# Cross-attention: how the 257th token's values reach the output

**Profile.** The page is one execution under the profiler, slowest core; times in us unless marked ns, Lnnn a source line. Parts: engine busy times, 40 slices in busy tenths (PEclk is TensorE's granted clock), DMA queues, the critical chain, the costliest instruction groups (busy, mean ns, idle before and its releaser), DMA issues. The chain is left out here.

```text
span 2419.7 us, 43455 instructions
## 1 busy us (share of the span) xinstructions
PE 2308.3 (95%) x13811; PEld 1987.4 (82%) x13811; DVE 1542.6 (64%) x4000; ACT 1155.1 (48%) x2259; POOL 1120.8 (46%) x960
## 2 busy tenths in 40 slices
PE   6999999999999999999999999889999999868997
PEld 5888878888888888888888888778888888657996
DVE  6555566666666666666666666664544767766764
ACT  4333345555555555555555555543333344315664
POOL 3444446566665666666666656500000111225775
PEclk9999999999999999999999999989999999968999
DMA  4533342222222222222222222455553000714665
GB/s 146 162 117 123 113 142 76 81 91 91 79 79 79 92 92 79 79 79 87 91 84 79 79 81 94 157 161 152 139 144 96 10 2 10 278 70 89 117 113 84
DMA packets 213019, 242.77 MB, mean 100 GB/s; under 512 B 11472, under 2 KB 163024, under 8 KB 211664
## 3 DMA queue, kind: packets, MB, share of 16 engines
q1 hardware_dynamic: 202640, 217.65, 28.2%
q0 software_dynamic: 10304, 24.12, 5.7%
HBM read 153.46 MB, written 88.28 MB: 100 GB/s over the span
## 5 line engine op out<-in xcount | busy, mean ns | idle before, releaser
L941 DVE TENSOR_REDUCE a_k_ms<-a_k_sq 128x4 f32<-128x512 f32 x512 | 344.1, 683 | 128.8 <-ACT a_k_sq L873 122.7
L873 ACT ACTIVATE a_k_sq<-a_ps_keys 128x512 f32<-128x512 f32 x516 | 307.4, 596 | 248.1 <-PE a_ps_keys L23 204.3
L21 PE MATMUL a_ps_keys<-keys_wk_hi,a_ctx_t_hi 128*128 128x512 f32 x1024 | 408.8, 399 | 0.0
L22 PE MATMUL a_ps_keys<-keys_wk_lo,a_ctx_t_hi 128*128 128x512 f32 x1024 | 403.7, 394 | 0.0
L23 PE MATMUL a_ps_keys<-keys_wk_hi,a_ctx_t_lo 128*128 128x512 f32 x1024 | 403.2, 394 | 0.0
L1099 POOL TENSOR_TENSOR a_k_rstd<-a_k_var,all_minus_half 128x16 f32<-128x16 f32 x128 | 371.7, 2904 | 10.4
L23 PEld LDWEIGHTS a_ps_keys<-keys_wk_hi,a_ctx_t_lo 128*128 128x128 f32 x1024 | 192.2, 188 | 45.1
L21 PEld LDWEIGHTS a_ps_keys<-keys_wk_hi,a_ctx_t_hi 128*128 128x128 f32 x1024 | 192.9, 188 | 41.3 <-ACT a_k_sq L873 0.6
L22 PEld LDWEIGHTS a_ps_keys<-keys_wk_lo,a_ctx_t_hi 128*128 128x128 f32 x1024 | 192.5, 188 | 38.9
L885 ACT ACTIVATE kept_x_res<-a_ps_turn 128x512 f32<-128x512 f32 x128 | 74.8, 584 | 237.3 <-PE a_ps_turn L846 237.3
L999 DVE TENSOR_TENSOR a_turned_parts<-a_ps_scores,a_turned_parts 16x256 fp32r<-16x256 f32 x64 | 26.5, 414 | 245.9 <-ACT a_turned_parts L890 245.9
(11 more groups left out here) (339 smaller groups left out, 6665.8 us busy)
## 6 DMA issues: line engine op xcount, KB each, us to landing
scores_scratch<-q_staged SPq DMA_DIRECT2D x64, 512.0 KB, 4.5
values_scratch<-kept_x_res SPq DMA_DIRECT2D x64, 512.0 KB, 3.0
ahead_u_in<-values_scratch SPq DMA_DIRECT2D x64, 512.0 KB, 5.1
keys_early<-scores_scratch SPq DMA_DIRECT2D x32, 512.0 KB, 3.3
a_q_in<-scores_scratch SPq DMA_DIRECT2D x32, 512.0 KB, 3.4
a_rows_in<-in_ctx_rows SPq DMA_DIRECT2D x64, 256.0 KB, 3.2
all_raw<-in_experts SPq DMA_DIRECT2D x8, 1473.5 KB, 11.6
keys_early<-in_ctx_t SPq DMA_DIRECT2D x32, 258.0 KB, 3.5
```

Source lines behind the costliest of these rows:

```text
L21: pe.matmul(out, left_hi, right_hi, start=first, stop=False)
L22: pe.matmul(out, left_hi, right_lo, start=False, stop=False)
L873: act.activation(k_sq[place][:, :], ps_keys[place][:, :], ACT.Square, scale=float(P) ** -0.5).then_inc(keys_squared, 1)
L941: dve.tensor_reduce(out, k_sq[place][:, :].rearrange("p (h d) -> p h d", h=4), AX_X, ALU.add).then_inc(keys_summed, 1)
```

**Starting point.**

| | before |
|---|---|
| median time | 2420.48 us |
| the profiled execution | 2421.46 us, span 2419.7 us |
| TensorE products busy | 2308.3 us (95%) |
| VectorE busy | 1542.6 us (64%) |
| ScalarE busy | 1155.1 us (48%) |
| GpSimd busy | 1120.8 us (46%) |
| mean granted TensorE clock | 0.978 of full speed |

**Computes.**

```python
q = (layernorm(x) @ Wq).reshape(B, Sq, H, D)     # B 64, Sq 32, H 16, D 128
k = (ctx @ Wk).reshape(B, Skv, H, D)             # Skv 257, context width 256
v = (ctx @ Wv).reshape(B, Skv, H, D)
q = rmsnorm(q, gq)
k = rmsnorm(k, gk)
scores = jnp.einsum('bqhd,bkhd->bhqk', q, k) * scale
attn = jax.nn.softmax(scores, axis=-1)
out = jnp.einsum('bhqk,bkhd->bqhd', attn, v)
x = x + out.reshape(B, Sq, H * D) @ Wo
```

**Change tried.** The last token's term is left out of TensorE's products. For each batch VectorE writes its probabilities 128 wide for each of four groups of heads, and TensorE turns each group, four transposes for one. The result has the probability of (head, query) in each column, the same in all 128 partitions; ScalarE copies it to `last_probs`. With the context on the partitions, the term is then a column times that row, and VectorE multiplies and adds while it takes each half out of `ps_turn`, in place of ScalarE's two copies. GpSimd picks the batch's column of the context from `last_columns`, which is loaded once. The three small loads per batch, the scratch `last_parts`, the signs and the clearing of the parts go.

```diff
@@ sync
                 def load_rows(i, k):
                     if within(i, k - 2):
                         sp.wait_ge(rows_lo, 2 * i + k - 1)
-                        sp.wait_ge(out_ready, CC * (2 * i + k - 1))
...
-                    for r in range(ROLES):
-                        sp.dma_start(row_parts[k % 2][r:P:Q, :].bitcast(F32),
-                                     last_parts[b, r:r + 1, :].to_broadcast([HG, C])).then_inc(row_parts_in[k % 2], 16)
...
+                sp.dma_start(last_columns[:, :, :], last_t.rearrange("(c p) b -> p c b", p=P)
+                             ).then_inc(last_columns_in, 16)
@@ tensor
-                    pe.transpose(ps_keys[0][:, 0:P], last_wide[:, :],
-                                 ident[:, :]).then_inc(last_prob_turned, 1)
+                    for g in range(HG):
+                        done = pe.transpose(ps_keys[0][:, g * P:(g + 1) * P], last_wide[:, g, :], ident[:, :])
+                    done.then_inc(last_prob_turned, 1)
...
-                    pe.wait_ge(row_parts_in[k % 2], 16 * ROLES * (i + k // 2 + 1))
+                    pe.wait_ge(last_probs_spread, b + 1)
                     for c in range(CC):
                         for t in range(ST):
-                            three_products(pe, ps_turn[c][:, :], [w[:, t, c * P:(c + 1) * P] for w in rows_hl],
-                                           [w[:, t, :] for w in probs_hl], t == 0, False)
-                        if c == 0:
-                            pe.wait_ge(parts_made, HG * b + HG)
-                        pe.matmul(ps_turn[c][:, :], row_parts[k % 2][:, c * P:(c + 1) * P], prob_parts[:, :],
-                                  start=False, stop=True).then_inc(out_ready, 1)
+                            done = three_products(pe, ps_turn[c][:, :], [w[:, t, c * P:(c + 1) * P] for w in rows_hl],
+                                                  [w[:, t, :] for w in probs_hl], t == 0, t == ST - 1)
+                        done.then_inc(out_ready, 1)
@@ scalar
-                    if within(i, k - 1):
-                        out_copy(i, k - 1, 1)
...
                     act.wait_ge(last_prob_turned, b + 1)
-                    act.activation(last_signed[:, :], ps_keys[0][:, 0:P], ACT.Copy,
-                                   scale=prob_sign[:, 0:1]).then_inc(last_prob_signed, 1)
+                    if within(i, k - 1):
+                        act.wait_ge(out_copied, CC * b)
+                    act.activation(last_probs[:, :], ps_keys[0][:, :], ACT.Copy).then_inc(last_probs_spread, 1)
...
-                    out_copy(i, k, 0)
@@ vector
+                def add_last(i, k):
+                    b = 2 * i + k
+                    if within(i, k - 2):
+                        dve.wait_ge(stored[k % 2], 16 * (i + k // 2))
+                    dve.wait_ge(last_column_ready, b + 1)
+                    dve.wait_ge(last_probs_spread, b + 1)
+                    for c in range(CC):
+                        dve.wait_ge(out_ready, CC * b + c + 1)
+                        dve.scalar_tensor_tensor(out_sb[k % 2][:, c, :], last_probs[:, :],
+                                                 last_column[k % 2][:, c:c + 1], ps_turn[c][:, :], ALU.mult,
+                                                 ALU.add).then_inc(out_copied, 1)
...
                     if within(i, k - 1):
-                        dve.wait_ge(out_ready, CC * b)
+                        add_last(i, k - 1)
                     dve.wait_ge(turned_hi, b + 2)
...
-                    dve.tensor_copy(last_wide[:, :].rearrange("p (g q) -> p g q", g=HG),
-                                    probs[:, :, L:S].to_broadcast([P, HG, Q])).then_inc(last_widened, 1)
+                    dve.tensor_copy(last_wide[:, :, :], probs[:, :, L:S].to_broadcast([P, HG, P])).then_inc(last_widened, 1)
...
-                    place_last(i, k)
@@ gpsimd
+                        pool.wait_ge(out_copied, CC * (2 * i + k - 1))
+                    if isinstance(i, int) and 2 * i + k == 0:
+                        pool.wait_ge(last_columns_in, 16)
+                    pool.tensor_copy(last_column[k % 2][:, :].unsqueeze(2),
+                                     last_columns[:, :, bass.ds(2 * i + k, 1)]).then_inc(last_column_ready, 1)
```

More of the change, by code:

```diff
@@ L536, in _, with attend @@
                 each_block(pool, block_of)
-def attend(nc, ctx_t, ctx_rows, ctx_last, last_parts, wk_hl, last_hl, early, ctx_t_ahead, queries_stored,
+def attend(nc, ctx_t, ctx_rows, last_t, wk_hl, last_hl, early, ctx_t_ahead, queries_stored,
            scores_scratch, values_scratch, wv, wv_hl, u_in, wo_ahead, stored, room, ident, minus_half, eps):
@@ L560, in attend @@
     SPARE = SP2
-    ROLES = 3
     FIRST = 8
@@ L580, in attend @@
         rows_hl = mem.pair("rows", [P, ST, C])
-        row_parts = [mem.sbuf(f"row_parts{i}", [P, C], F32R) for i in range(2)]
-        last_rows_hl = mem.pair("last_rows", [B, C])
         q_in = [early_places(CC * H * Q).rearrange("p (c n) -> p c n", c=CC), mem.sbuf("q_in1", [P, CC, H * Q])]
@@ L600, in attend @@
         probs_hl = mem.pair("probs", [P, ST, H * Q])
[L601 to L605, removed]
+        last_wide = mem.sbuf("last_wide", [P, HG, P])
+        last_probs = mem.sbuf("last_probs", [P, H * Q])
+        last_columns = mem.sbuf("last_columns", [P, CC, B])
+        last_column = [mem.sbuf(f"last_column{i}", [P, CC]) for i in range(2)]
         spread = mem.sbuf("spread", [P, HG, P], F32R)
@@ L609, in attend @@
         out_sb = [places(CC * H * Q).rearrange("p (c n) -> p c n", c=CC) for i in range(2)]
-        last_rows = places(C)[0:B, :]
         spread_f32 = places(HG * P).rearrange("p (g n) -> p g n", g=HG)
@@ L625, in attend @@
         rows_lo = mem.sem("rows_lo")
[L626 to L631, removed]
+        last_columns_in = mem.sem("last_columns_in")
+        last_column_ready = mem.sem("last_column_ready")
         q_hi = mem.sem("q_hi")
@@ L638, in attend @@
         keys_root = mem.sem("keys_root")
-        roles_drawn = mem.sem("roles_drawn")
-        roles_half = mem.sem("roles_half")
-        roles_made = mem.sem("roles_made")
         parts_cleared = mem.sem("parts_cleared")
@@ L653, in attend @@
         last_prob_turned = mem.sem("last_prob_turned")
-        last_prob_signed = mem.sem("last_prob_signed")
-        parts_made = mem.sem("parts_made")
+        last_probs_spread = mem.sem("last_probs_spread")
         factor_last = mem.sem("factor_last")
@@ L727, in _ @@
                 load_q(0, 0)
-                sp.dma_start(last_rows[:, :], ctx_last.rearrange("b a c -> b (a c)")).then_inc(last_rows_in, 16)
+                sp.dma_start(last_columns[:, :, :], last_t.rearrange("(c p) b -> p c b", p=P)
+                             ).then_inc(last_columns_in, 16)
                 load_q(0, 1)
                 load_ctx_t(0, 2)
[L731 to L735, removed]
                 load_rows(0, 0)
@@ L879, in squares @@
                             square(unit(i, k, u), u % 2, False)
[L881 to L885, removed]
                 def one(i, k):
@@ L900, in one @@
                     squares(i, k + 1, range(1, 2))
-                    if within(i, k - 1):
-                        act.wait_ge(last_prob_turned, b)
                     for g in range(HG):
@@ L924, in _ @@
                 squares(0, 0, range(TURN_AT))
-                act.wait_ge(parts_cleared, 2)
+                act.wait_ge(parts_cleared, 1)
                 act.wait_ge(turned, 1)
@@ L933, in _ @@
                 squares(0, 0, range(LAST_AT, UNITS))
-                act.wait_ge(roles_made, 1)
                 by_pairs(act, one, 1)
-                out_copy(B // 2 - 1, 1, 1)
             @block.vector
@@ L1035, in _ @@
                 ctx_t_high(0, 0)
[L1036 to L1043, removed]
                 for n in range(KN):
@@ L1056, in _ @@
                 q_high(0, 0)
[L1057 to L1065, removed]
+                first_sums(range(2, TURN_AT))
+                dve.wait_ge(parts_cleared, 1)
                 dve.wait_ge(turned_hi, 1)
@@ L1072, in _ @@
                 by_pairs(dve, one, 1)
+                add_last(B // 2 - 1, 1)
             @block.gpsimd
@@ L1116, in _ @@
                 ctx_t_low(0, 0)
-                pool.memset(prob_parts[:, :].bitcast(F32), 0.0).then_inc(parts_cleared, 1)
-                for r in row_parts:
-                    pool.memset(r[:, :].bitcast(F32), 0.0).then_inc(row_cleared, 1)
                 pool.memset(turned_parts[:, :].bitcast(F32), 0.0).then_inc(parts_cleared, 1)
@@ L2658, in perceiver_layer @@
     x_rows = nc.dram_tensor("x_rows", (B * Q, M), F32).ap()
-    last_parts = nc.dram_tensor("last_parts", (B, 3, C), F32).ap()
     with ExitStack() as stack:
@@ L2687, in perceiver_layer @@
                     wo_places = [x_res[:, TILES - 4 * (i + 1):TILES - 4 * i, :] for i in range(2)]
-                    attend(nc, a["ctx_t"], a["ctx_rows"], a["ctx_last"], last_parts, wk_hl, last_hl, early, ctx_t_ahead,
```

(3 more changed lines are left out.)

**Forecast.** TensorE's gapless issue was taken to bound the stage: 0.13 us less per batch, 8 to 9 us over 64 batches, less 3 us of waiting, about -6, rounded to -5.5. Forecast 2415.0 us, range 2409.0 to 2422.0.

**After the run.** Change in run time: -0.35%.

The kernel takes 2412.23 us (median of 14 runs, 2407.84 to 2414.89) where the one before takes 2419.93 us beside it (14 runs, 2414.92 to 2423.89). The ratio is 0.9965, 95% interval 0.9958 to 0.9973: 6.5 to 10 us faster.

The account below looks back on a forecast made before the run.

Parts of the forecast that it names:

- the products: Two 512-column TensorE products from the signed parts go, 2 x 0.23 = 0.46 us of TensorE less per batch.
- the start of the stage: Before the loop over batches: some clearing and one round trip go, worth under 1 us.
- the transposes: Three more TensorE transposes per batch, about 0.11 us each, add 0.33 us.
- the wait at the turn: Between batches, VectorE's add delays its low-half write of the turned factors; TensorE waits 0.05 us per batch, 3 us in all.
- The rest of the removed work: Three small loads, four small VectorE writes and two ScalarE copies out per batch lie off TensorE's path.
- the deadline: TensorE wants VectorE's low-half write at +1.39 us from the factor transpose; the write would end near +1.35 to +1.45.
- The risk named: Add takes 0.9 us with handover, TensorE waits 0.25 us each turn: 16 us against 9 saved, 2428 us; slower 0.14.

**Why the prediction was right.**

**The main cause is TensorE's own work per batch.** The change takes two 512-column products per batch away from TensorE and gives it three transposes, and the products cost more. The prediction said that TensorE issues without a gap in this stage, so that these decide. That is what was measured. With the two products taken out of the kernel before and all else left, the loop over the batches went from 1194.4 to 1165.2 us, 0.46 us per batch. With three of the four transposes taken out of the changed kernel it went from 1187.6 to 1165.5 us, 0.35 us per batch. Their difference is 0.11 us per batch, 7 us over the loop. The two kernels so reached, 1165.2 and 1165.5 us, give TensorE the same work and differ only in the other engines' part of the change, which costs 0.3 us. So the change is taken apart into -29.2, +0.3 and +22.1 us, and that is the 6.8 us by which the loop became shorter. The whole kernel became 7.7 us shorter (2419.93 to 2412.23 us, 95% interval of the ratio 0.9958 to 0.9973).

The prediction had 2415.0 us in a range of 2409 to 2422: 5.5 us of gain where 7.7 came, a little under the interval's 6.5 to 10 us. Its terms without the rounding give 0.13 x 64 = 8.3 us less 3.2 us, and under 1 us for the start of the stage. Two of them are off with opposite signs: the transposes were taken about 1 us too cheap over the loop, the wait at the turn 2 to 3 us too dear. That the sum came this close owes something to that.

**The products: sized right.** 0.46 us forecast, 0.46 measured.

**The transposes: nearly.** 0.33 us forecast from the spacing of eight others (0.11 each), 0.35 measured.

**The rest of the removed work: right that it is free.** With the three small loads per batch put back into the changed kernel, it took 2411.26 us and its loop the same 1187.6 us. The signs, the small writes, ScalarE's copies out and the wider copy of the last probability (428 ns in place of 228) are covered by the 0.3 us above. ScalarE lost 53 us of busy time and VectorE gained 19, and neither shows in the loop by more than that.

**The wait at the turn: mis-sized.** The prediction gave back 0.05 us per batch, 3 us in all, because VectorE's add comes before its write of the low half of the turned key factors, which TensorE needs for the factor products. Times here count from the factor transpose, the instruction by which TensorE turns those factors. The add is as long as forecast (0.747 us; forecast 0.68 to 0.75), and the write ends at +1.39 us, in the forecast's 1.35 to 1.45.

The step that failed is the deadline. The prediction set it at +1.39, the start of the weight load for the first factor product before the change, and held the end of the write against it. The load follows the end of the write by 0.12 us (+1.39 to +1.51), which the prediction left out of this comparison; by its deadline that alone would be a wait of 0.12 us per batch. But before the change that load had nothing to wait for and stood 0.22 us ahead of its product. With the add it stands only 0.11 us ahead, and the product starts at +1.62, against +1.61 before the change. So the later load costs the product almost nothing. With ScalarE's copies put back in place of the add, the loop was 1.0 us shorter: the term measures 0.016 us per batch, a third of the forecast, and the 0.3 us above makes it smaller still.

The weight load takes 0.19 us, so by its recorded start the product began before the load was over. The Trainium skill, "TensorE: Matmul & The Clock Gate", section "Architectural detail: the array is 16× 32×32, not 1× 128×128", says that a product can begin before its weight load is complete; this trace agrees, with a load recorded at 1011.51 us, 188 ns long in the mean, and its product at 1011.62 us.

**The risk named was real, and close, but priced too high.** The prediction's way to no gain was an add of 0.9 us at the turn: 0.25 us of waiting per batch, 2428 us. With one more VectorE copy of 0.42 us there, the kernel took 2430.92 us, its loop 18.3 us longer, 0.29 us per batch, all but 0.03 us of the 0.32 by which the write had moved. The add has next to no room left. An add of 0.9 us would end 0.15 us later than the 0.747 us measured; by these figures that costs at most 0.15 us per batch, about 10 us, and the kernel would take about 2422 us (an estimate from these runs), not 2428.

**The start of the stage: small, and not resolved.** The prediction expected under 1 us from less clearing and one round trip less. From the first product of the stage to the first factor transpose it is 22.7 us before (346.04 to 368.7) and 22.0 after (347.56 to 369.6). But it is 23.7 us (345.7 to 369.4) in the changed kernel with the three loads put back, and 25.5 us (346.7 to 372.2) in the kernel before without the two products, so 0.7 us is within what varies there. From the last factor transpose to the first product of the next stage it is 19.7 us before (to 1582.8) and 19.0 after (1557.2 to 1576.2), 19.4 with the loads put back, which is not resolved either. In these two traces the stage is 8.1 us shorter, of which the 6.8 us of the loop are shown. The two profiled executions differ by 11 us; the other 3 us lie in stages that the change leaves alone. From the first product of the next stage to the first of the experts it was 605.6 us in the profile before and 602.1 after, and with the two products alone taken out of the kernel before it was 602.0 us, so that difference is not the change's.

**What to carry to other kernels.**

Where TensorE issues without a gap, count its instructions by the distance between their starts. Here the loads, copies and signs on other engines were free; VectorE's step stayed so until it ended later than TensorE's next need, and from there on 0.29 of 0.32 us counted. Read that deadline from the start of the product, and ask what its weight load really needs: in a trace where the load waits for nothing, it starts earlier than it has to. Add the time from the other engine's end to the load, 0.12 us here. Moving work from TensorE to an engine with idle time paid here though VectorE's busy time rose by 19 us, but an extra step between two TensorE instructions that depend on each other should be laid beside the slack before the next one is added.

**What was not expected of the hardware.**

An idle time shown ahead of a weight load (0.17 us per batch here, "issue", 10 us over the loop) cost only 0.01 us at the product. With one more copy the load showed 0.48 us of idle time ahead of it and the product came 0.24 us later (+1.86 against +1.62), and the four factor products took 0.71 us in place of 0.64.

Two VectorE instructions can overlap in the records: the copy put behind the add started 0.08 us before the add's recorded end. The 0.42 us copy therefore moved the next write by 0.32 us. Not every pair does: without the copy, the write started 0.03 us after the add's end (1010.95 to 1010.98).

VectorE's copy of 512 float32 columns within SBUF takes 428 ns and its multiply and add of 512 with one operand in PSUM 747 ns. The Trainium skill, "VectorE: DVE Perf Modes", section "Why PSUM operands drop a tier", says that an operand in PSUM keeps a float32 operation at the lowest speed, which these two numbers agree with, though the two operations differ in more than the operand's place.
